# Cross attention: turning the softmax sums to one column a head on TensorE, inverting them there, and spreading the inverses back over 32 rows

### What does this kernel compute?

```python
def _L0_xattn_ref(q, k, v):          # q = layernorm(x), k = v = ctx
    N_HEAD = 8
    b, d, m = q.shape                # 16, 256, 512
    c = v.shape[1]
    h = N_HEAD
    qh = q.reshape(b * h, d // h, m)
    kh = k.reshape(b * h, d // h, -1)
    vh = v.reshape(b * h, c // h, -1)
    scale = 1.0 / jnp.sqrt(jnp.asarray(d // h, dtype=q.dtype))
    qk = jnp.einsum('bdm,bdn->bmn', qh, kh) * scale
    sm = jax.nn.softmax(qk, axis=-1)
    ret = jnp.einsum('bmn,bcn->bcm', sm, vh)
    return ret.reshape(b, c, m)
...
x = x + _L0_attn_ref(_layernorm(x, axis=-1), ...)
x = x + _L0_xattn_ref(_layernorm(x, axis=-1), ctx_2048, ctx_2048)
x = x + _L0_ffn_ref(_layernorm(x, axis=-1), ...)
```

### Which lines change?

The sums of one half (128 rows of `l_sb`, four heads of 32 equal rows) are multiplied by every 32nd column of the identity, which gives one column a head: 16 columns for a half. VectorE inverts those 16 columns into `rl`. TensorE spreads them back: each column, broadcast to 32 columns, is the stationary operand and the identity the moving one. ScalarE copies the result to `l_sb`. Both halves are done in the next step: `turn_sums` ahead of quad 0, `spread_inverses` ahead of quad 1, ScalarE's copies behind the exponentials of quad 2, and `residual` waits for these. Four more turns of the `t_ps` banks are taken a step.

```diff
--- before.py
+++ after.py
@@ -856,7 +835,7 @@
 
 def cross_attention(nc, x1, context, router, ident, rank, x2, xt, comb):
 
-    T_ITEMS, M_ITEMS, E_ITEMS, QUAD_ITEMS = 8, 32, 32, 8
+    T_ITEMS, M_ITEMS, E_ITEMS, QUAD_ITEMS = 12, 32, 32, 8
     PSLOTS = 4
     BEATS = [3, 4, 5, 5, 4, 4, 7, 0]
     with ExitStack() as ctx:
@@ -895,6 +874,7 @@
         nm_t = sb("nm_t", [64, P], F32R)
         probs = sb("probs", [P, PSLOTS, 4, 512], F32)
         l_sb = sb("l_sb", [P, NT, 512], F32)
+        rl = sb("rl", [P, NT, XC, 4], F32)
         o_sb = sb("o_sb", [P, NT, 512], F32)
         x2_sb = sb("x2_sb", [P, NT, D], F32)
         x3n = sb("x3n", [P, NT, D], F32)
@@ -1047,6 +1027,7 @@
                     load(b + 2)
                 if prev:
                     store_x2(b - 1)
+                    T.skip(4)
                 for t in range(NT):
                     sp.dma_start(x1r_sb[:, t, :], rows(x1, b * NT + t)).then_inc(x1r_loaded, 16)
                 if after:
@@ -1108,7 +1090,7 @@
                 pool.wait_ge(x1r_loaded, n * 32 + 32)
                 for t in range(NT):
 
-                    pool.wait_ge(rl_done, (n * NT + t) * 2 + 2)
+                    pool.wait_ge(rl_done, n * NT + t + 1)
                     g.tensor_tensor(o_sb[:, t, :], o_sb[:, t, :], l_sb[:, t, :], ALU.mult).then_inc(o_done, 1)
                     pool.wait_ge(o_done, n * NT + t + 1)
                     g.tensor_tensor(x2_sb[:, t, :], o_sb[:, t, :], x1r_sb[:, t, :], ALU.add).then_inc(x2_ready, 1)
@@ -1184,6 +1166,16 @@
                 act.wait_ge(t_full[s], u + 1)
                 a.copy(dst, src(t_ps[s])).then_inc(t_free[s], 1)
 
+            def inverses_out(T, n):
+
+                T.skip(2)
+                for t in range(NT):
+                    s, u = T.take()
+                    act.wait_ge(t_full[s], u + 1)
+                    a.copy(l_sb[:, t, :], t_ps[s][:]).then_inc(t_free[s], 1)
+                    act.wait_ge(t_free[s], u + 2)
+                    act.sem_inc(rl_done, 1)
+
             def split_hi_part(T, n):
 
                 act.wait_ge(xt_stored, n * 32 + 1)
@@ -1239,6 +1231,8 @@
                 for q in range(QUAD_ITEMS):
                     if q + 1 < QUAD_ITEMS:
                         exp_quad()
+                    if q == 1 and prev:
+                        inverses_out(T, b - 1)
                     if q == 2 and after:
                         context_hi_part(b + 2)
                     if q == 2 and older:
@@ -1261,6 +1255,7 @@
             def epilogue(T):
                 weighted_values(B - 1, 1)
                 exp_gates(B - 2)
+                inverses_out(T, B - 1)
                 combine_out(T, B - 2)
                 split_hi_part(T, B - 1)
                 logits_out(T)
@@ -1324,11 +1319,13 @@
                 v.scalar_tensor_tensor(out=nm[:, 32:64].bitcast(F32R), in0=mx[:], scalar=-1.0, in1=nm[:, 0:32],
                                        op0=ALU.mult, op1=ALU.subtract).then_inc(nm_ready, 1)
 
-            def invert(n, t, half):
-
-                dve.wait_ge(sums_out, n * NT + t + 2)
-                sums = l_sb[:, t, half * 256:half * 256 + 256]
-                v.reciprocal(sums, sums).then_inc(rl_done, 1)
+            def invert(T):
+
+                for t in range(NT):
+                    s, u = T.take()
+                    dve.wait_ge(t_full[s], u + 1)
+                    v.reciprocal(rl[:, t].rearrange("p c j -> p (c j)"), t_ps[s][:, 0:XC * 4]).then_inc(t_free[s], 1)
+                T.skip(NT)
 
             def split_lo_part(T, n):
                 for j in range(2):
@@ -1411,11 +1408,9 @@
                             maxima(M, lo, hi - lo)
 
                     if q == 0:
-                        if prev:
-                            invert(b - 1, 1, 0)
                         beside(first, middle)
                         if prev:
-                            invert(b - 1, 1, 1)
+                            invert(T)
                         beside(middle, last)
                         if after:
                             x1_statistics(b + 2)
@@ -1439,10 +1434,6 @@
                         if prev:
                             split_lo_part(T, b - 1)
                         beside(middle, last)
-                    elif q in (5, 6):
-                        beside(first, middle)
-                        invert(b, 0, q - 5)
-                        beside(middle, last)
                     else:
                         beside(first, last)
                     if q == 6 and nxt:
@@ -1455,8 +1446,7 @@
                     T.skip(1)
 
             def epilogue(T):
-                invert(B - 1, 1, 0)
-                invert(B - 1, 1, 1)
+                invert(T)
                 combine(B - 2)
                 T.skip(1)
                 x2_statistics(B - 1)
@@ -1531,6 +1521,29 @@
                 pe.sem_inc(passed, 1)
                 transposes(T, [lg_t[:, t * P:t * P + P] for t in range(NT)])
 
+            def turn_sums(T, n):
+
+                for t in range(NT):
+                    s, u = T.take()
+                    pe.wait_ge(t_free[s], u + 1)
+                    pe.wait_ge(sums_out, n * NT + t + 2)
+                    pe.sem_inc(passed, 1)
+                    for c in range(XC):
+                        ins = mm(t_ps[s][:, 4 * c:4 * c + 4], l_sb[:, t, c * P:c * P + P], idf[:, 0:P:32],
+                                 start=(c == 0), stop=(c == XC - 1), skip_group_check=True)
+                    ins.then_inc(t_full[s], 1)
+
+            def spread_inverses(T):
+                for t in range(NT):
+                    s, count = T.done(2)
+                    pe.wait_ge(t_free[s], count)
+                    s, u = T.take()
+                    for c in range(XC):
+                        for j in range(4):
+                            ins = mm(t_ps[s][32 * j:32 * j + 32, c * P:c * P + P], rl[:, t, c, j:j + 1].to_broadcast([P, 32]), idf[:],
+                                     start=(c == 0), stop=(c == XC - 1), skip_group_check=True)
+                    ins.then_inc(t_full[s], 1)
+
             def turn_combine(T, n):
                 pe.wait_ge(ct_ready, n * 2 + 2)
                 transposes(T, [ct[:, t, :] for t in range(NT)])
@@ -1586,6 +1599,10 @@
                     pe.wait_ge(stacked[nslot], nuse * 384 + 384)
                 done = 0
                 for q in range(QUAD_ITEMS):
+                    if q == 0 and prev:
+                        turn_sums(T, b - 1)
+                    if q == 1 and prev:
+                        spread_inverses(T)
                     if q == 2 and older:
                         turn_combine(T, b - 2)
                     if q == 3 and prev:
@@ -1617,6 +1634,8 @@
                     sum_probs(q)
 
             def epilogue(T):
+                turn_sums(T, B - 1)
+                spread_inverses(T)
                 turn_combine(T, B - 2)
                 turn_x2(T, B - 1)
                 logits(T)
```

### What did one profiled run look like?

How to read it: one execution, slowest core, us unless ns; L and a number is a source line. 1 busy time by engine, 2 the same in 40 slices (tenths; PEclk the granted TensorE clock), 3 DMA queues, 4 the chain that set the end, 5 groups by cost and what they waited for, 6 DMA issues and landing times. The chain is left out here.

```text
span 5167.6 us, 66394 instructions
## 1 busy us (share of the span) xinstructions
PE 4650.0 (90%) x22840; PEld 3275.8 (63%) x22840; DVE 2158.8 (42%) x4083; ACT 2097.5 (41%) x3141; POOL 1398.8 (27%) x729
## 2 busy tenths in 40 slices
PE   5888888889898885888888699999999999999999
PEld 4655555555565542333333488888888888888887
DVE  4554445445454434777777222222222222222222
ACT  2444444444444442444444333333333333333333
POOL 1111111111111102222221244444444444444443
PEclk9999999999999996888888899999999999999999
DMA  1000000000000004444342323224233333233322
GB/s 41 14 15 15 14 14 14 15 23 16 17 14 15 15 14 107 116 121 118 113 115 86 143 99 134 99 100 139 99 133 102 133 102 133 100 133 105 115 100 80
DMA packets 147700, 398.05 MB, mean 77 GB/s; under 512 B 21793, under 2 KB 47777, under 8 KB 147105
## 3 DMA queue, kind: packets, MB, share of 16 engines
q1 hardware_dynamic: 147488, 395.44, 23.7%
HBM read 298.36 MB, written 44.04 MB: 66 GB/s over the span
## 5 line engine op out<-in xcount | busy, mean ns | idle before, releaser
L1726 POOL TENSOR_TENSOR f_w_lo<-f_w_raw,f_w_hi 128x1536 fp32r<-128x1536 f32 x264 | 923.5, 3498 | 1318.9 <-ACT f_w_hi L1738 1318.9
L1775 DVE TENSOR_TENSOR f_h<-f_act_g,f_u 128x512 f32<-128x512 f32 x264 | 181.5, 687 | 1458.7 <-PE f_u L1803 1416.3
L428 ACT ACTIVATE d_probs<-d_e 128x512 f32<-128x512 f32 x768 | 447.9, 597 | 515.4 <-PE d_e L742 340.7
L565 DVE TENSOR_REDUCE d_mx<-d_m 128x2 f32<-128x256 f32 (+1 forms) x1024 | 548.5, 555 | 243.2 <-PE d_m L729 221.2
L722 PE MATMUL d_m<-d_k_st,d_q_st 128*128 128x256 f32 x2048 | 506.8, 334 | 78.7 <-DVE d_rot_s L557 37.9
L1749 ACT CAST f_h_hi<-f_h 128x512 fp32r<-128x512 f32 x264 | 163.8, 621 | 945.9 <-DVE f_h L1778 945.9
L1738 ACT CAST f_w_hi<-f_w_raw 128x1664 fp32r<-128x1664 f32 x264 | 419.5, 1589 | 233.8 <-PE f_y L1815 185.5
L722 PEld LDWEIGHTS d_m<-d_k_st,d_q_st 128*128 128x128 f32 x2048 | 341.2, 192 | 270.4 <-issue 104.8
L1232 ACT ACTIVATE c_probs<-c_e 128x512 f32<-128x512 f32 x512 | 290.8, 599 | 308.1 <-PE c_e L1554 300.7
L1815 PE MATMUL f_y<-f_w_hi,f_h_hi 128*128 128x512 f32 x1056 | 411.9, 390 | 0.6
L1314 DVE TENSOR_REDUCE c_mx<-c_m 128x1 f32<-128x512 f32 x512 | 331.6, 679 | 192.1 <-PE c_m L1505 190.7
(11 more groups left out here) (180 smaller groups left out, 7480.3 us busy)
## 6 DMA issues: line engine op xcount, KB each, us to landing
f_w_raw<-weights_in SPq DMA_DIRECT2D x264, 832.0 KB, 4.4
d_x_sb<-x_in SPq DMA_DIRECT2D x64, 256.0 KB, 3.0
c_q_st<-c_qh SPq DMA_DIRECT2D x128, 128.0 KB, 2.3
c_k_st<-c_kh SPq DMA_DIRECT2D x128, 128.0 KB, 3.0
x_scratch<-d_x_sb SPq DMA_DIRECT2D x32, 256.0 KB, 2.0
c_x_sb<-x_scratch SPq DMA_DIRECT2D x32, 256.0 KB, 2.8
c_ctx_sb<-context_in SPq DMA_DIRECT2D x32, 256.0 KB, 3.8
c_q_st<-c_ql SPq DMA_DIRECT2D x64, 128.0 KB, 2.3
```

The lines of the kernel that those rows point to most:

```text
L428: a.activation(probs[:, k % PSLOTS, gi, :], e_ps[e % 2][:], ACT.Exp, scale=HD ** -0.5).then_inc(e_free[e % 2], 1)
L565: v.tensor_reduce(mx[:, t, :, hh], m_ps[slot][:].rearrange("p (b k) -> p b k", b=2)[:, :, 0:P * (t + 1)], AX_X, ALU.max).then_inc(m_free[s ...
L1726: g.tensor_tensor(w_lo[:, s, :], w_raw[:, s, 0:WN], w_hi[:, s, 0:WN].bitcast(F32), ALU.subtract).then_inc(w_ready, 1)
```

### What were the times without the change?

| what | value |
|---|---|
| median of 3 runs | 5168.3 us (5166.22 to 5171.66) |
| span of the profiled execution | 5167.6 us |
| TensorE (PE) busy | 4650.0 us, 90% |
| VectorE (DVE) busy | 2158.8 us, 42% |
| ScalarE (ACT) busy | 2097.5 us, 41% |
| GpSimd (POOL) busy | 1398.8 us, 27% |

### What happened to the run time?

Run time went up by 2.2%.

The changed kernel takes 5285.5 us (median of 4 runs, 5282.57 to 5289.66) against 5170.0 us for the kernel before beside it: ratio 1.0224, 95% interval 1.021 to 1.0239. It is 115.6 us slower, or 7.7 us in each of the 15 steps that have the new work. Beside the last two experiments one of the eleven runs of the kernel before took 5460.4 us, at a granted clock of 0.82 where the ten others had about 0.95 and took 5157.7 to 5176.5 us; it is left out, and the median of those ten is 5171.8 us.

What follows compares the result with a forecast made beforehand. TensorE and VectorE were taken to take turns in the cross attention, with TensorE waiting where VectorE is late. 6 + 5 + 1 - 1 = 11 us a step, over 15 steps and an end part, gave about +175: 5343 us, range 5265 to 5415.

Steps and rivals of the forecast that it cites:

- TensorE's added matmuls: Cross attention, on TensorE's path: turning the sums 3 us and spreading the inverses 3 us, together 6 us a step lost.
- the late residual: GpSimd's residual, moved later, delays VectorE's first normalisation; the maxima behind it stop TensorE some 5 us more a step.
- more low clock: Longer TensorE idle time may bring more of the low clock, a value group taking 1.94 for 1.07 us: 1 us a step.
- the end part: Work beyond the 15 steps, counted with them in the forecast of about +175 us; 10 us of it.
- the relief of VectorE: Four reciprocals a step removed, 7 us of VectorE; at most 1 us a step given back, in quads 5 and 6.
- the prediction's sum: VectorE reaches its first normalisation at about 2196 and is released at about 2201.5 us.
- The other side: Added matmuls fall into TensorE's 9 us idle a step, VectorE's 7 us come back: near 5140 us; chance of faster 0.04.

Runs made afterwards that it cites:

- the last two experiments: Changed kernel with its residual released early and x2 scaled by the sums, 5216.7 us; kernel before with short reciprocals and late residual, 5192.3 us.

### Why the prediction came out where it did

The prediction said 5343 us, 5265 to 5415, and slower by 11 us a step: 6 for TensorE's added matmuls, 5 for the late residual, 1 for more low clock, less 1 for the reciprocals taken off VectorE, and 10 us for the end part. Measured were 5285.5 us against 5170.0, 7.7 us a step with the end part in it. The direction and both mechanisms of the loss held. Two terms were mis-sized: the relief of VectorE, which was worth 2.9 us a step and not 1, and the late residual with its clock, which cost 4.7 and not 6. Both errors, and the 10 us for the end part, made the forecast too high.

**The causes.** The main cause is the work added to TensorE together with its copies on ScalarE: 89 us. With all of that work and the residual kept early the kernel took 5216.7 us, 44.9 us more than the kernel before beside it; with the long reciprocals cut alone it took 5124.9 us, 44.0 us less. The second cause, nearly as large, is the residual that now starts only after the exponentials of quad 2, the spreading and the first copy: 71 us, the difference between +115.6 us for the changed kernel and +44.9 us once the residual was released early again. Against both stands the relief of VectorE, 44 us. That 89 + 71 - 44 makes 116 is no test, since the three were taken one after another on the way from the one kernel to the other. The test is the same term in other company. The late release cost 65.6 us when it alone was put into the kernel before (5234.5 us), 65 us when it was put into the kernel with the reciprocals cut (5192.3 us), and 71 us with all the added work there. The added work cost 89 us with the residual early and 95 us with it late. So the terms nearly add up, and the added work is the largest in either order.

**The added matmuls: 6 us a step predicted, 5.9 measured (89 / 15).** The prediction took the turning of the sums as 16 instructions like transposes and the spreading as 8 short value groups, 3 us each. The trace has 1.9 to 3.4 us for the first, 2.6 in the mean, and 1.92 us for the second in most steps: 4.5 us together and not 6. Quads 0 and 1 are nevertheless 5.2 us longer, and TensorE's idle time in them, 0.5 us a step, didn't shrink. The difference is the clock: their granted clock is 0.76 with the added work and 0.84 without it. An estimate from these rows: 17.3 us at 0.76 are 13.2 us at the full clock, and 12.1 us at 0.84 are 10.2, so about 3 us are the new work itself and about 2 are low clock. That the sum of 6 fits this well is partly luck. It also depends on the company: with most of these matmuls left out and the late residual kept, only 42 us came back (5243.0 us). Quads 0 and 1 became 4.2 us shorter there, but quads 3 and 4 became 1.3 us longer, where the same instructions ran at a granted clock of 0.78 for 0.82. The copies on ScalarE were not taken out alone; TensorE's waits for ScalarE in quads 0 to 2 are 0.9 us a step with and without them.

**The late residual: 5 us a step predicted and 1 for more low clock, 4.7 measured (71 / 15).** The wait was as forecast almost to the microsecond: VectorE waits 5.28 us for GpSimd's deviation (5.5 by the prediction's sum), and TensorE stands 5.92 us at the third scores of quad 2, where it stands 0.55 us with the residual early. The rest of quad 2 was not as forecast. Behind the wait the clock is low: the granted clock of quad 2 is 0.68 for 0.92, and TensorE is busy there for 8.1 us and not 5.9 with the same matmuls, 2.2 us where the prediction allowed 1. Two things gave back what it left out. The wait for the normalised x2, 3.5 us in the mean with the residual early, is 1.9 us with it late, because VectorE comes to that normalisation later and GpSimd's subtractions are then partly done. And quads 3 and 4 are 0.8 us shorter (13.0 for 13.8 us), at a clock of 0.82 for 0.78. In sum quad 2 is 5.7 us longer and the step 4.7. Putting the deviation ahead of the residual in GpSimd's order took 34 us off (5251.0 us), which shows the same chain from the other side; the other 37 us of the late residual stayed.

**The relief of VectorE: 1 us a step predicted, 2.9 measured (44 / 15).** This is the step that failed. The prediction gave it back only in quads 5 and 6, since nothing on TensorE waited for VectorE in quads 0 and 1. From quad 5 on it did bring 1.1 us. Quads 0 and 1 brought 1.3 more and quads 3 and 4 another 0.6, with next to no wait of TensorE ended there. What the trace shows is the clock: in quads 0 and 1 the mean granted clock was 0.84 for 0.75 and in quads 3 and 4 0.79 for 0.75, and in one step the second of quad 0's two groups took 1.05 us for 1.93. Why less work on VectorE moved TensorE's clock stays open. A wait list alone doesn't hold this term.

**The other side.** The prediction's strongest way to a faster kernel was that the added matmuls fall into TensorE's idle time and VectorE's 7 us come back. The first half didn't happen. Of the second, 2.9 us of 7 came back, and only 0.8 us of that as shorter waits for maxima.

The Trainium skill's page "SBUF — State Buffer", section "Who interferes with whom", says that VectorE and GpSimd share one pair of SBUF ports by an exclusive lock, which a `tensor_scalar` can take in its two-port modes: whoever issues first has the pair for the whole instruction, and the other waits. The trace agrees in kind. In the kernel before, the two normalisations of x2 took 4.38 us together, where they overlap both of GpSimd's subtractions:

```profile
2195.81 4.38 DVE L1297 TENSOR_SCALAR c_x3n<-c_x_sb,c_mv,c_rstd 128x512 f32<-128x512 f32 x2
```

```profile
2195.08 2.35 POOL L1100 TENSOR_TENSOR c_ql<-c_xn,c_qh 128x1024 fp32r<-128x1024 f32 x1
2197.39 2.52 POOL L1102 TENSOR_TENSOR c_kl<-c_ctx_sb,c_kh 128x1024 fp32r<-128x1024 f32 x1
```

In the changed kernel they took 2.87 us, from 2283.70 on, where only the second of the subtractions is still to run (2283.47 to 2285.83). The same operation takes about 0.54 us alone.

### What carries over to other kernels?

Removing repeated elements from an engine that isn't the one that ends the waits is worth only what the others get back: 7 us a step off VectorE gave 2.9, while 4.5 us of small matmuls on the engine that carries the step cost 5.9 with the clock that they brought. Before a result is moved later, look at what stands behind its consumer in program order: here the four long residual operations were hardly urgent, but a 0.9 us pair behind them was. The late residual cost 4.7 us a step, and putting the pair ahead of it gave back 2.2 of them (34 us). And read the granted clock of a stretch beside its waits: in this kernel a wait of 5.4 us more came with 2.2 us more of TensorE time at the low clock behind it.

### What did the runs show of the hardware that wasn't expected?

- 64 matmul instructions with 128 columns and 32 columns of weights took 1.92 us together, 30 ns each. Each writes 32 of the 128 rows of its bank, four of them in turn, as in the value groups. 16 instructions with 4 columns and full 128 x 128 weights took as long or longer, 1.84 to 3.53 us.
- The granted clock was 1.00 over the 6 us before TensorE's idle time of 5.92 us and 0.51 over the 7 us behind it; a value group took 1.06 us before and 1.94 behind, the two levels of the clock (2.4 and 1.2 GHz). The Trainium skill's page "TensorE: Matmul & The Clock Gate", section "HAM oscillation — how this bites in real kernels", describes idle gaps that throttle the clock again for the work behind them. The group after the gap agrees.
- The same instructions of quads 0 and 1, without any added work, took 10.7 us at a granted clock of 1.00, 11.9 at 0.86 and 13.5 at 0.75. Which of these a step got changed when VectorE's reciprocals were cut and nothing else: the mean clock of that stretch rose from 0.75 to 0.84.
- A normalisation of 128 x 512 took 1.07 us each beside GpSimd's residual and 0.50 without (pairs of 2.14 and 1.00 us): moving GpSimd's order removed a 5.28 us wait and brought this one.
